# Convolving V into the chunk's layout, and a new order of stores and loads, in a gated delta-rule kernel

### What does this kernel compute?

```python
q = silu(causal_depthwise_conv(x @ Wq, conv_q_w))     # 4 taps
k = silu(causal_depthwise_conv(x @ Wk, conv_k_w))
v = silu(causal_depthwise_conv(x @ Wv, conv_v_w))
gk = -exp(A_log) * softplus(x @ Wgk + dt_bias)
beta = sigmoid(x @ Wb + bb)
q, k = rope(l2norm(q)), rope(l2norm(k))               # per head

def step(S, ins):
    q_t, k_t, v_t, g_t, b_t = ins
    S = S * exp(g_t)
    delta = b_t * (v_t - k_t @ S)
    S = S + outer(k_t, delta)
    return S, q_t @ S

o = scan(step, 0, (q, k, v, gk, beta))
o = o * rsqrt(mean(o * o) + EPS) * gnorm_w * silu(x @ Wg)
x = x + o @ Wo
```

### Which lines change?

V is no longer stored with Q and K, loaded by head and scaled by beta on VectorE. TensorE convolves it with the activations as weights and a diagonal tap matrix as moving operand, which leaves it in the layout that `UU` has, and it goes to `u_dram` and back in whole rows. Beta is now folded into the decay table `DT`, and `IDU` becomes the negative identity. SyncE's order is new, the output store has two buffers, and ScalarE, VectorE and TensorE take the steps of the output block later in the pass.

```diff
-        CD = EXP[:, 11264:12032].rearrange("p (m h k n) -> p m h k n", m=3, h=KC, k=TAPS)
+        CD = EXP[:, 11264:11776].rearrange("p (m h k n) -> p m h k n", m=2, h=KC, k=TAPS)
-        RX = part(3, DH, TB)
-        RQ, RK, RV = RX[:, 0, :, :], RX[:, 1, :, :], RX[:, 2, :, :]
+        RX = part(2, DH, TB)
+        RQ, RK = RX[:, 0, :, :], RX[:, 1, :, :]
+        CDV = part(KC, TAPS, P)
-        OGT = WZ[:, 0, 0:NT * C].rearrange("p (h n) -> p h n", h=KC)
+        OGT = CV[:, 0, :, :]
-        OSQ = WZ[:, 1, 0:NT * C]
+        OSQ = CV[:, 1, :, :].rearrange("p h n -> p (h n)")
-        US = WZ[:, 0, 0:TB * DH].rearrange("p (c j v) -> p c j v", c=NCH, j=CH)
-        OB = part(2 * C).rearrange("p (b q v) -> p b q v", b=B, q=4)
+        OB = [part(2 * C).rearrange("p (b q v) -> p b q v", b=B, q=4) for _ in range(2)]
-        u_dram = nc.dram_tensor("u2", (NBLK, NCH, CH, P, DH), F32, kind="Internal").ap()
+        u_dram = nc.dram_tensor("u2", (NBLK, 2, P, COLS), F32, kind="Internal").ap()
...
             def stage_store(r):
-                sp.dma_start(u_dram[r].rearrange("c j p v -> p (c j) v"), US.rearrange("p c j v -> p (c j) v"))\
-                    .then_inc(stage_stored.sem, 16)
...
             def stage_load(r, g, before):
-                for bp in range(4):
-                    ps = slice(HEADS * bp, HEADS * bp + HEADS)
-                    sp.dma_start(UU[32 * bp:32 * bp + 32, g].rearrange("p b h v -> p b (h v)"),
-                                 u_dram[r, HALF * g:HALF * g + HALF].rearrange("c j (b p) v -> (c j) b p v", b=2)
-                                 [:, :, ps, :].rearrange("t b h v -> t b (h v)")).then_inc(zu_loaded[g].sem, 16)
+                sp.dma_start(UU[:, g].rearrange("p b h v -> p (b h v)"), u_dram[r, g]).then_inc(zu_loaded[g].sem, 16)
...
+            def values_store(j):
+                for g in range(2):
+                    sp.wait_ge(cv_ready.sem, cv_ready.at(j, 4 + g + 1))
+                    sp.dma_start(u_dram[j, g], CV[:, 2, g, :]).then_inc(stored.sem, 16)
...
@@ SyncE, body
-                out(0, 3)
+                out(0, 5)
                 if outp:
                     save_input(j - 3)
-                out(3, 6)
+                out(5, 6)
...
                 if prep:
                     stage_store(j - 1)
-                out(6, 7)
                 if blk:
                     conv_store(j, 0)
-                if prep:
-                    updates_store(j - 1)
-                out(7, 8)
+                out(6, 7)
                 if prep:
                     if not chain:
                         sp.wait_ge(rec_zeroed, 3)
+                    sp.wait_ge(stored.sem, stored.at(j, 0))
                     sp.wait_ge(stage_stored.sem, stage_stored.at(j, 0))
                     stage_load(j - 1, 0, chain)
-                    sp.wait_ge(kp_stored.sem, kp_stored.at(j, 0))
-                    updates_load(j - 1, 0)
-                if blk:
-                    conv_store(j, 1)
-                    conv_store(j, 2)
-                    sp.wait_ge(gs_ready.sem, gs_ready.at(j, 2))
-                    sp.dma_start(gate_dram[j], GS[:, :, :].rearrange("p h n -> p (h n)")).then_inc(stored.sem, 16)
-                if chain:
-                    load_output(j - 2)
                 if blk:
                     sp.wait_ge(gb_stored.sem, gb_stored.at(j, 2))
-                    sp.wait_ge(stored.sem, stored.at(j, 7))
-                    for m in range(3):
-                        sp.dma_start(RX[:, m, :, :].rearrange("p d t -> p (d t)"),
-                                     qkv_dram[j, m].rearrange("b (h d) t -> (b h) (d t)", d=DH))\
-                            .then_inc(rec_loaded.sem, 16)
                     for m in range(2):
                         sp.dma_start(EGB[:, m, :], gb_dram[j, m].rearrange("b h t -> (b h) t"))\
                             .then_inc(rec_loaded.sem, 16)
                     sp.dma_start(ROPE.rearrange("p m d t -> p (m d t)"), a["rope"][j].partition_broadcast(P))\
                         .then_inc(rec_loaded.sem, 16)
+                    conv_store(j, 1)
+                if prep:
+                    updates_store(j - 1)
+                if blk:
+                    sp.wait_ge(qk_stored.sem, qk_stored.at(j, 4))
+                    for m in range(2):
+                        sp.dma_start(RX[:, m, :, :].rearrange("p d t -> p (d t)"),
+                                     qkv_dram[j, m].rearrange("b (h d) t -> (b h) (d t)", d=DH))\
+                            .then_inc(rec_loaded.sem, 16)
+                if prep:
+                    sp.wait_ge(kp_stored.sem, kp_stored.at(j, 0))
+                    updates_load(j - 1, 0)
+                out(7, 8)
+                if chain:
+                    load_output(j - 2)
+                if blk:
+                    values_store(j)
+                    sp.wait_ge(gs_ready.sem, gs_ready.at(j, 2))
+                    sp.dma_start(gate_dram[j], GS[:, :, :].rearrange("p h n -> p (h n)")).then_inc(stored.sem, 16)
                 if prep:
                     stage_load(j - 1, 1, chain)
                     updates_load(j - 1, 1)
...
@@ TensorE
+            def convolve_values(g, bank):
+                for b2 in range(2):
+                    for h in range(KC):
+                        for tap in range(TAPS):
+                            for bp in range(4):
+                                last = nc.tensor.matmul(PS[32 * bp:32 * bp + 32, bank,
+                                                           C * b2 + P * h:C * b2 + P * h + P],
+                                                        lhsT=PRE[:, 2, h, 4 * b2 + bp, tap + 32 * g:tap + 32 * g + 32],
+                                                        rhs=CDV[:, h, tap, :], start=tap == 0, stop=tap == TAPS - 1,
+                                                        tile_position=(0, 32 * bp))
+                last.then_inc(conv_ready.sem, 1)
...
-                        convolve(m - 3, 0, (7, 0, 7)[m - 3])
+                        if m < 5:
+                            convolve(m - 3, 0, (7, 0)[m - 3])
+                        else:
+                            convolve_values(0, 7)
...
@@ ScalarE, body
-                if outp:
-                    act.wait_ge(og_loaded.sem, og_loaded.at(o, 3))
-                    if chain:
-                        act.wait_ge(stage_stored.sem, stage_stored.at(r2 + 1, 0))
-                    act.activation(OSQ, OT.rearrange("p i n -> p (i n)"), ACT.Square).then_inc(osq_ready.sem, 1)
                 D(0)
                 if blk:
                     act.wait_ge(stats_ready.sem, stats_ready.at(j, 1))
                     act.activation(sd[:, :], mv[:, :, 1], ACT.Sqrt, bias=eps[:, 0:1]).then_inc(std_ready.sem, 1)
+                S(0)
                 if outp:
-                    act.wait_ge(oss_ready.sem, oss_ready.at(o, 1))
-                    act.activation(OSS, OSS, ACT.Sqrt, bias=eps[:, 0:1], scale=1.0 / DH).then_inc(orms_ready.sem, 1)
-                S(0)
+                    act.wait_ge(og_loaded.sem, og_loaded.at(o, 3))
+                    act.wait_ge(qk_stored.sem, qk_stored.at(j if blk else NBLK, 0))
+                    act.activation(OSQ, OT.rearrange("p i n -> p (i n)"), ACT.Square).then_inc(osq_ready.sem, 1)
...
@@ VectorE, body
                 if blk:
                     combine(j)
                     ln_stats(j, stats, mv, stats_ready)
-                if outp:
-                    output_squares(o)
-                if blk:
                     ln_rows(j, std_ready, sd, rs, mv, xn, norm_ready)
                 G(1)
                 if outp:
-                    output_gated(o)
+                    output_squares(o)
                 if prep:
                     sums(r)
...
                     decays(r)
                 G(2)
+                if outp:
+                    output_gated(o)
                 if prep:
                     normal(r)
                 G(3)
                 if outp:
-                    output_added(o)
+                    dve.wait_ge(og_turned.sem, og_turned.at(o, 1))
                 if prep:
                     gram_k(r)
                 G(4)
+                if outp:
+                    output_added(o)
...
```

More of the change, by code:

```diff
@@ L216, in two_layers @@
         OT = WZ[:, 0, 0:NT * C].rearrange("p (i n) -> p i n", i=NT)
-        OGT = WZ[:, 0, 0:NT * C].rearrange("p (h n) -> p h n", h=KC)
+        OGT = CV[:, 0, :, :]
         GT = WZ[:, 0, NT * C:2 * NT * C]
-        OSQ = WZ[:, 1, 0:NT * C]
+        OSQ = CV[:, 1, :, :].rearrange("p h n -> p (h n)")
         PR2 = RX[:, 0:2, :, :].rearrange("p m d t -> p (m d t)")
-        US = WZ[:, 0, 0:TB * DH].rearrange("p (c j v) -> p c j v", c=NCH, j=CH)
         AM = part(CH, CH, NCH)
-        DT, ND = part(NCH, CH, CH), part(NCH, CH, CH)
+        DT = part(NCH, CH, CH)
         DEL, HEAD = part(CH, CH), part(NCH, CH)
@@ L226, in two_layers @@
         GM = part(NCH)
-        NBG = EG0
         OSS = part(NT * HEADS)
```

(103 more changed lines are left out.)

### Where does the old version spend its time?

The page is one execution under the profiler, slowest core; times in us unless marked ns, Lnnn a source line. Parts: engine busy times, 40 slices in busy tenths (PEclk is TensorE's granted clock), DMA queues, the critical chain, the costliest instruction groups (busy, mean ns, idle before and its releaser), DMA issues. The chain is left out here.

```text
span 3520.1 us, 52956 instructions
## 1 busy us (share of the span) xinstructions
PE 2437.4 (69%) x17626; PEld 1257.2 (36%) x17627; DVE 1555.5 (44%) x2945; ACT 1238.2 (35%) x2133; POOL 320.6 (9%) x348
## 2 busy tenths in 40 slices
PE   3888706664576585675645668888887599899990
PEld 1444403442233233232223432222222455566660
DVE  3666411222775586576562326565653311111123
ACT  1222202222255365455435324454544411233320
POOL 0000060004000000000000220000000060000006
PEclk9878858997788797787868878899998599999995
DMA  8000022223645534634641662122210031211115
GB/s 245 30 0 0 0 84 82 86 83 83 167 82 121 124 55 106 132 53 98 121 68 37 217 163 63 49 69 57 57 55 3 2 124 41 85 45 46 45 42 143
DMA packets 385412, 278.39 MB, mean 79 GB/s; under 512 B 226400, under 2 KB 360688, under 8 KB 383216
## 3 DMA queue, kind: packets, MB, share of 16 engines
q1 hardware_dynamic: 372592, 241.64, 27.4%
q0 software_dynamic: 12672, 34.62, 3.3%
HBM read 149.63 MB, written 126.39 MB: 78 GB/s over the span
## 5 line engine op out<-in xcount | busy, mean ns | idle before, releaser
L2383 DVE TENSOR_REDUCE R<-PS 128x1 f32<-128x512 f32 x512 | 323.3, 685 | 175.8 <-PE PS L1332 173.9
L1811 ACT ACTIVATE R<-PS 128x1024 f32<-128x1024 f32 x256 | 260.7, 1020 | 245.5 <-PE PS L1347 244.9
L1482 PE MATMUL PS<-EXP,R 128*128 x576 | 274.9, 601 | 0.0
L1332 PE MATMUL PS<-EXP 96*128 96x512 bf16 x512 | 193.9, 420 | 76.2 <-DVE R L2383 48.2
L1222 PE MATMUL PS<-R,EXP 32*32 32x512 f32 x1536 | 187.5, 631 | 64.4 <-DVEq L2329 61.8
L1644 ACT ACTIVATE EXP<-PS 32x512 f32<-32x512 f32 x256 | 150.5, 588 | 185.0 <-PE PS L1207 182.2
L2517 DVE TENSOR_TENSOR R<-R,PS 128x512 f32<-128x512 f32 x72 | 49.5, 688 | 371.9 <-PE PS L1482 371.9
L1207 PE MATMUL PS<-EXP 128*24 128x64 f32 x4096 | 85.6, 248 | 150.2 <-ACT EXP L1635 149.2
L1347 PE MATMUL PS<-EXP 97*128 97x512 bf16 x512 | 163.5, 406 | 32.6 <-DMA EXP<-R 30.8
L1635 ACT ACTIVATE EXP<-PS 32x512 f32<-32x512 f32 x256 | 150.2, 587 | 64.8 <-PE PS L1186 62.3
L1357 PE MATMUL PS<-R,EXP 128*32 128x512 f32 x1024 | 150.3, 662 | 2.2 <-ACT R L1811 2.2
(11 more groups left out here) (333 smaller groups left out, 4064.4 us busy)
## 6 DMA issues: line engine op xcount, KB each, us to landing
EXP<-stack SPq DMA_DIRECT2D x384, 64.0 KB, 2.2
qkv<-EXP SPq DMA_DIRECT2D x48, 256.0 KB
R<-qkv SPq DMA_DIRECT2D x24, 512.0 KB, 6.0
stack<-EXP SPq DMA_DIRECT2D x64, 192.0 KB, 2.7
xs<-WA SPq DMA_DIRECT2D x5, 2048.0 KB, 16.6
R<-xs SPq DMA_DIRECT2D x80, 128.0 KB, 2.0
ys<-R SPq DMA_DIRECT2D x80, 128.0 KB, 1.7
xs<-WA SPq DMA_DIRECT2D x4, 2304.0 KB, 17.7
```

What stands on the lines that cost most here:

```text
L1332: nc.tensor.matmul(PS[:, s % 2, :], lhsT=q[0:SROWS, 0, hh, qt * P:qt * P + P], rhs=q[0:SROWS, 1, hh, :], start=True, stop=True).then_inc(m ...
L1482: last = nc.tensor.matmul(PS[:, bank, :], lhsT=XST[u][:, h, :], rhs=w[:, bass.ds(e, 1), h, :].rearrange("p e n -> p (e n)"), start=h == 0, ...
L1811: act.activation(PT[kt % 2][:, 2 * hp:2 * hp + 2, :], PS[:, 3 + 2 * hp:5 + 2 * hp, :], ACT.Exp, scale=DH ** -0.5).then_inc(exp_ready.sem, 1)
L2383: dve.tensor_reduce(MXS[n % 2][:, s:s + 1], PS[:, s % 2, :], AX.X, ALU.max)\
```

### How fast was the old version?

| | before |
|---|---|
| median of 3 runs | 3516.95 us (3514.17 to 3523.88) |
| profiled execution, own time | 3521.88 us |
| span of the profile | 3520.1 us |
| PE busy | 2437.4 us (69%) |
| PE weight loads | 1257.2 us (36%) |
| VectorE busy | 1555.5 us (44%) |
| ScalarE busy | 1238.2 us (35%) |
| granted TensorE clock, mean | 0.846 |
| DMA packets | 385412, of which 226400 under 512 B |

### What was predicted before the run?

The prediction took waits at pass boundaries, not PE, to bound the recurrent phase. From 3517 us it took 91 us for seven shorter passes and added 5 us for the V convolution, giving 3431; it forecast 3430 us, range 3390 to 3472.

### What happened to the run time?

New time over old: 0.9708, so faster.

| | before | after |
|---|---|---|
| median | 3520.41 us (4 runs) | 3419.12 us (4 runs, 3415.09 to 3423.97) |
| ratio to before, 95% interval | | 0.9708 (0.9691 to 0.9724) |
| profiled execution, own time | 3521.88 us | 3423.97 us |
| span of the profile | 3520.1 us | 3422.2 us |
| PE busy | 2437.4 us | 2424.7 us |

What follows compares the result with a forecast made beforehand.

Steps and rivals of the forecast that it cites:

- The bound of a pass: Recurrent phase, 127.0 us a pass: PE doesn't bound it but waits, and VectorE's long preparation chain starts late, behind ScalarE's wait.
- The output block lands about 7 us earlier: Pass boundary: with whole-row u transfers, first stage load and gate load issued earlier, the output block was estimated about 7 us earlier.
- About 8 us from squaring Q and K without waiting for deltas and states: ScalarE: output square follows first deltas and states, so squares of Q and K no longer wait for these, about 8 us.
- 3 us of gating fall behind the reduction: VectorE: the reduction starts about 15 us earlier, and the 3 us of output gating now falls behind it.
- the multiplication by beta (about 1 us) goes: VectorE: the multiplication of V by beta, about 1 us, is gone from the pass.
- 13 us a pass, seven passes, 91 us: Recurrent phase: net, a pass is 13 us shorter; seven passes have chain and output together, 91 us in all.
- The V convolution, 10 us more work and 5 on the path: PE: new V convolution 4.3 us a group against 3.64 to 6.47; about 10 us added work, 5 on the path.
- The strongest way to slower: Updates' load waits behind stores and loads of Q and K; delaying each first update by 3 us gives about 3540 us.

### Why the prediction came out right, and where steps of it failed

The main cause: in the kernel before, ScalarE squared the output block ahead of the chain's first deltas, and so sat 26.84 us waiting for the gate load while the first deltas, the first update, the first states and the squares of Q and K stood behind it. VectorE's long preparation, which sets the length of a pass, starts with a reduction of those squares. With that one statement put back into the changed kernel it lost 48 of its 101 us (ratio to the kernel before 0.9845 against 0.9708); with the whole new order of ScalarE, VectorE and TensorE put back it lost 63 us. The gain is not this order's alone: put by itself into the kernel before, it gave only 21 us.

In what follows the times are those of one pass with chain and output, if nothing else is said, and "after the gate projection" counts from the matmul that closes the pass before (1446.02 in the kernel before, 1400.87 in the changed one).

- **The bound of a pass.** The prediction said that PE doesn't bound a pass, and that what counts is when VectorE's preparation can start. Shown: in the two kernels and six variants of the changed one, the time from the first reduction of this preparation to the end of the pass was 82 to 87 us, and the time up to that reduction ranged from 33.5 us (changed) to 44.6 us. The change moved it from 43.8 to 33.5 us after the gate projection.
- **"The output block lands about 7 us earlier": this step failed.** It landed 30.66 us after the gate projection against 31.74 us, 1.1 us earlier, and 1.7 us earlier on average over six passes. The prediction counted the stores taken from ahead of the output load, and overlooked that the last output store, which that load has to wait for, had itself gone behind the stage load, Q, K and kp: it is issued 12.7 us after the gate projection instead of 0.3 us ahead of it, and SyncE stood for another 8.7 us until it had landed. The block would have come earlier without SyncE's new order: with only the V path and the second output buffer changed it landed at 27.0 us, and adding SyncE's order to these put it back to 31.0 us; in the changed kernel with SyncE's old order it landed at 28.9 us. The Trainium skill, "DMA: Bandwidth & Descriptors", section on queues, rings and completion order, says that on each DMA engine descriptors are consumed in ring order. The 8.7 us that the store took behind the loads fit that; no run here moved the store alone.
- **About 8 us from squaring Q and K without waiting for deltas and states.** This held: the squares began 1486.18 - 1477.76 = 8.4 us behind the landing before, and 1432.49 - 1431.53 = 1.0 us behind it after, which is 7.5 us. It is the largest single part of the gain.
- **3 us of gating fall behind the reduction, and the multiplication by beta (about 1 us) goes.** The gating did move, but the prediction overlooked that it had held up the reduction too: the squares of Q and K were done at 1488.09, and the reduction began only at 1489.85, when VectorE was through with the gating. That is 1.8 us more, so that the time between landing and reduction fell from 12.1 to 2.9 us, by 9.2 us. Behind the reduction the rest of the pass took in 3.1 us of gating and shrank by 1.0 us all the same: VectorE had stood idle there for 2.85 us, waiting for ScalarE's square root, and waits 0.81 us now, and the multiplication by beta that is gone had taken 1.93 us, nearly twice the estimate.
- **13 us a pass, seven passes, 91 us.** In the pass shown, 1.1 + 9.2 + 1.0 = 11.3 us. From the gate projection of block 2 to the last output projection, which spans the seven passes, the traces show 1928.21 - 1066.08 = 862.1 us before and 1832.45 - 1052.49 = 780.0 us after: 82.1 us, or 11.7 us a pass. Most of what is left came from the two passes before these, which the sum left out. The pass of block 1, which has no chain, went from 81.1 to 70.7 us; it took 77.7 us with SyncE's old order put back and 69.0 us with V on its old way, so 7.0 of these 10.4 us are SyncE's order. The pass of block 2 went from 120.2 to 115.9 us, and no run shows which part did that.
- **The V convolution, 10 us more work and 5 on the path.** On PE the new form took 60.2 us in all (3.76 us a group), and the old form's share was 187.5 - 132.1 = 55.4 us. It added 4.8 us of busy time, half the estimate; how much of that lies on the path no run shows.
- **The updates' load behind Q and K.** The strongest way to slower didn't come true: the first update starts 21.9 us after the gate projection instead of 35.1 us. It is now this load that ends its wait, of 5.75 us.

The other two parts of the change, by what their removal cost: SyncE's order 39 us, V's path 37 us (each uncertain by some 10 to 15 us). They aren't independent. SyncE's order brings Q, K, the decays and the rope table ahead of the output block. That helps where the engines' order lets the square of Q and K follow that of the block at once: with SyncE's old order it waited 6.81 us for the rope table, and 10.40 us where V also took its old way. Without the engines' new order, SyncE's order changed nothing that these runs resolve (0.9886 with it, 0.9909 without). The engines' order by itself gave 21 us, V's path with the second output buffer 32 us; SyncE's order alone and the second buffer alone weren't tried.

So the total came out at 3419 us against 3430 forecast, and that it came so close is in part luck: the seven passes gave 82 us, where the sum had 91 less 5, and the two passes that it left out gave 15 us more. Within a pass, some 6 us too many for the output block were made up in part by the 1.8 us of gating that no longer held up the reduction, by the idle time that took up the gating, and by the larger share of beta.

### What carries over to other kernels?

When an in-order engine serves both a recurrence and side work, look for the one statement that waits for the latest transfer and ask what stands behind it; moving it after the steps that don't need it can be worth more than making the transfer earlier. When transfers are put in a new order, follow each load back to the store that it waits for: taking work from ahead of the load gains little if its own store has moved back too. Try orders of different engines together, since each can hide the gain of the other.

### What did the runs show that was not expected?

A store of many short rows can show its cost on the next transfer issued. Behind the u store (512 KB in rows of 64 bytes), the gm store of 4 KB took 6.39 us to issue on SyncE's queue; without the u store it took 3.33 us in the same pass of the changed kernel. The time shows on the line of gm, but putting the u store back brought it back, to 6.39 us again. So it was in every pass: 5.66 to 6.90 us in the three kernels with the u store, 2.59 to 3.46 us in the five without it.

The output load's landing moved little however its issue moved: issued 23.2 us after the gate projection it had landed, with the gate load behind it, at 30.7 us, and issued at 17.3 us (SyncE's old order, 1441.33 - 1424.05) at 28.9 us. Going out 5.9 us earlier brought 1.8 us. This fits a queue with a backlog at the boundary of passes; that reading is argued, not isolated.
